# Self attention of a decoder layer: scores in their own PSUM banks, residuals one step earlier

## The edit

The PSUM map of self attention is laid out anew: scores get half of banks 2 and 3, transposes and queries share bank 0, keys and the output projection share bank 1, and the values share bank 2 with scores. Waits follow: the scores of tile i no longer wait for merged heads but for the evicted values of the tile, the values wait for the mask of the tile before, the weighing waits for the merged heads of the tile before it, keys wait for the residual of an earlier tile, and the output projection waits for evicted keys. The residual of tile i-2 is done in step i, behind the sums and reciprocals, in place of that of tile i-3 in the middle of the step; its store to x1 moves with it. The reciprocals now stand ahead of the merging in every step. The products of weights at the end of the sweep use banks 0, 2 and 3.

```diff
@@ -46,14 +46,6 @@
     return 0 <= t < NT
 
 
-def self_finished(i, p):
-
-
-    if i < NT - 1:
-        return [(i - 3, 1 - p)] if live(i - 3) else []
-    return {NT - 1: [(NT - 4, 1 - p), (NT - 3, p)], NT: [(NT - 2, p)], NT + 1: [(NT - 1, p)]}.get(i, [])
-
-
 def last(t):
 
     return t == NT - 1
@@ -252,11 +244,13 @@
 
 
 
-        a_t = bank[1][:, E:2 * E].rearrange("p (k t) -> p k t", k=KT)
-        a_qp = bank[1][:, 0:E].rearrange("p (f t) -> p f t", f=KT)
-        a_vp = bank[0][:, E:2 * E]
-        a_kp = bank[2][:, 0:E].rearrange("p (f t) -> p f t", f=KT)
-        a_y = bank[3][:, 0:E]
+        a_t = bank[0][:, E:2 * E].rearrange("p (k t) -> p k t", k=KT)
+        a_qp = bank[0][:, 0:E].rearrange("p (f t) -> p f t", f=KT)
+        a_vp = bank[2][:, E:2 * E]
+        a_kp = bank[1][:, 0:E].rearrange("p (f t) -> p f t", f=KT)
+        a_y = bank[1][:, E:2 * E]
+
+        a_s = banks[:, 2:4, 0:E]
         heads = quad[:, :, 0:P].rearrange("p n (g j l) -> p n g j l", g=KT, j=2)
 
 
@@ -304,6 +298,7 @@
 
 
         product_kinds = [("ternary", 0), ("gamma", 0), ("keys", 0)] + [("queries", g) for g in range(4)] + [("values", g) for g in (1, 0, 3, 2)]
+        product_banks = (0, 2, 3)
 
         product_turns = {(NT - 1, 0): range(0, 3), (NT - 1, 1): (3, 4), (NT, 1): (5, 6)}
         block = ctx.enter_context(nc.Block())
@@ -412,8 +407,8 @@
                     load_x(i + 3, 1 - p)
                 load_weights(i)
                 load_weights_late(i)
-                for t, parity_t in self_finished(i, p):
-                    store_x1(t, parity_t)
+                if live(i - 2):
+                    store_x1(i - 2, p)
 
             sweep(step_a)
 
@@ -651,7 +646,7 @@
 
             def product_out(n):
                 eng.wait_ge(products_ps, n + 1)
-                src = bank[n % 3] if n < 7 else quad[:, (n - 7) % 2, :]
+                src = bank[product_banks[n % 3]] if n < 7 else quad[:, (n - 7) % 2, :]
                 kind, g = product_kinds[n]
                 if kind == "ternary":
                     out_t, src = wff_t[:, :, :], src[:, 0:E].bitcast(BF16).rearrange("p (k n) -> p k n", k=KT)
@@ -799,6 +794,7 @@
                 if t == 0:
                     eng.wait_ge(in_wqkv[2], 16)
                 need(eng, a_v, t)
+                need(eng, a_masked, t)
                 for k in range(KT):
                     final = eng.matmul(a_vp, xt[:, p, k, :], wqkv[:, k, 2 * E:3 * E], start=k == 0, stop=k == KT - 1)
                 final.then_inc(a_v_ps, 1)
@@ -807,6 +803,8 @@
                 eng.wait_ge(a_xt, t + 1)
                 if t == 0:
                     eng.wait_ge(in_wqkv[1], 16)
+
+                need(eng, a_x1, t - 3)
                 project_xt(t, p, a_kp, KT, a_k, a_k_ps)
 
             def scores_a(t, p):
@@ -814,14 +812,15 @@
                 eng.wait_ge(a_k, t + 1)
 
 
+
                 need(eng, a_masked, t)
-                need(eng, a_o, t - 1)
+                eng.wait_ge(a_v, t + 1)
                 eng.sem_inc(pe_begun, 1)
 
                 for g in range(2):
                     for n in range(NPT):
                         for u in range(2):
-                            final = eng.matmul(quad[32 * n:32 * n + 32, u, g * P:g * P + P],
+                            final = eng.matmul(a_s[32 * n:32 * n + 32, u, g * P:g * P + P],
                                               qt[rows[u], p, g, 32 * n:32 * n + 32],
                                               kx[rows[u], p, g, :, 32 * n:32 * n + 32],
                                               start=True, stop=True)
@@ -829,7 +828,8 @@
 
             def weigh_a(t, p):
 
-                eng.wait_ge(a_masked, upto(t + 2))
+
+                need(eng, a_o, t)
                 eng.wait_ge(a_v, t + 1)
                 eng.wait_ge(a_pt, t + 1)
                 eng.sem_inc(pe_begun, 1)
@@ -845,6 +845,7 @@
             def project_a(t, p):
                 eng.wait_ge(a_o, t + 1)
                 need(eng, a_x1, t)
+                eng.wait_ge(a_k, upto(t + 4))
                 if t == 0:
                     eng.wait_ge(in_wout, 16)
                 for k in range(KT):
@@ -853,14 +854,16 @@
 
             def product(n, heads_of=range(4)):
                 kind, g = product_kinds[n]
-                dst = bank[n % 3] if n < 7 else quad[:, (n - 7) % 2, :]
+                dst = bank[product_banks[n % 3]] if n < 7 else quad[:, (n - 7) % 2, :]
 
                 if n >= 7:
 
                     eng.wait_ge(k_out, 2)
                     need(eng, products, n - 1 if n >= 9 else 0)
                 elif n < 3:
-                    eng.wait_ge((a_v, a_q, a_k)[n], NT)
+                    eng.wait_ge((a_q, a_v, a_masked)[n], NT)
+                    if n == 1:
+                        eng.wait_ge(a_masked, NT)
                 else:
                     eng.wait_ge(products, n - 2)
                 if kind == "ternary":
@@ -905,7 +908,8 @@
 
                 eng.wait_ge(k_out, g + 1)
                 if g == 0:
-                    eng.wait_ge(a_x1, NT)
+
+                    eng.wait_ge(products, 6)
                 need(eng, kvn_out, g)
                 for j in range(GT):
                     final = eng.transpose(group_kvnp[:, g % 2, j, :], kall[rows[0], 0, GT * g + j, :], ident[rows[0], 0:KVC])
@@ -1200,7 +1204,7 @@
                 eng.wait_ge(a_s_ps, t + 1)
                 need(eng, a_diff, t - 1)
                 eng.tensor_tensor(sm[:, p, 0:512].rearrange("p (u h m) -> p u h m", u=2, h=HP),
-                                  quad[:, 0:2, 0:E].rearrange("p u (h m) -> p u h m", h=HP),
+                                  a_s.rearrange("p u (h m) -> p u h m", h=HP),
                                   causal[:, None, None, :].to_broadcast([P, 2, HP, L]), ALU.add).then_inc(a_masked, 1)
 
             def row_max(t, p, width, masked, done, half=None):
@@ -1247,8 +1251,6 @@
                 eng.tensor_tensor(own, own, k_sw[g][KVC:, :, :], ALU.add).then_inc(k_rot, 1)
 
             def step_a(i, p):
-                if i == NT - 1:
-                    residual_a(NT - 4, 1 - p)
                 if live(i):
                     mask_a(i, p)
                     row_max(i, p, L, a_masked, a_max)
@@ -1258,19 +1260,17 @@
                     statistics(0, p, xall[:, 0, :], x_in[p], nth(0, p), stat, mv, a_stat, a_mean, a_xh)
                 if live(i + 2):
                     standardise(i + 2, p, xall[:, i + 2, :], mv, rstd, xh, a_rstd, a_xt_ps, i + 1, a_xh)
-                for t, parity_t in self_finished(i, p):
-                    if t != NT - 4:
-                        residual_a(t, parity_t)
                 if live(i + 3):
                     statistics(i + 3, 1 - p, xall[:, i + 3, :], x_in[1 - p], nth(i + 3, 1 - p), stat, mv, a_stat, a_mean, a_xh)
+                if i == NT - 1:
+                    residual_a(i - 2, p)
                 if live(i):
                     sums(i, p, L, a_exp, a_sum)
-                if i == NT - 1:
                     reciprocals(i, p, a_sum, a_rec)
+                if live(i - 2) and i != NT - 1:
+                    residual_a(i - 2, p)
                 if live(i - 1):
                     merge_heads(i - 1, 1 - p)
-                if live(i) and i < NT - 1:
-                    reciprocals(i, p, a_sum, a_rec)
                 setup_a(i)
 
             eng.wait_ge(fills, 4)
```

## What the kernel has to compute

```python
x = x + self_attention(layernorm(x))        # x: (32, 64, 256); 16 heads of 16, causal over the first axis (32)
x = x + cross_attention(layernorm(x), ctx)  # latent keys and values, rotary parts, a window by segment id
x = x + feed_forward(layernorm(x))          # ternary weights, quantised rows, then * gamma * scale + bias
```

```python
qkv = einsum('lne,fe->lnf', layernorm(x), w_qkv)
attn = softmax(where(causal, einsum('lnhd,mnhd->nhlm', q * 16**-0.5, k), -inf))
out = einsum('nhlm,mnhd->lnhd', attn, v).reshape(l, n, e) @ w_out.T
```

## Where the time went without the edit

| | before |
|---|---|
| median of 3 runs | 343.4 us (343.33 to 343.62) |
| profiled execution: time, span | 343.63 us, 341.6 us |
| granted TensorE clock over the span | 0.989 |
| PE, DVE, ACT, POOL busy | 317.8, 279.3, 155.4, 165.5 us |
| PE and DVE busy from 70 to 90 us | 18.02 and 15.77 of 20 us |
| start of the mask (L1202) in seven steps | 48.40, 54.19, 60.43, 66.21, 72.48, 78.42, 84.90 us |
| half of a weight (256 KB) issued at 80.98 us, with nothing just ahead of it: issue to landing | 2.9 us |
| half of a weight (256 KB) issued at 76.72 us, right behind a store and a load of 128 KB each | 5.9 us |
| issue of the x1 store (L392), and of the x load (L316) | 0.56 and 0.55 us |

### One profiled run, no edit

One profiled execution on the slowest core, in us unless ns is written; L12 is line 12 of the kernel. 1 busy time (PEld: TensorE's weight loads), 2 busy tenths in 40 slices (PEclk: granted clock), 3 DMA queues, 4 the chain that ended last, 5 costly groups with the idle time before them and its releaser, 6 DMA issues.

```text
span 341.6 us, 13173 instructions
## 1 busy us (share of the span) xinstructions
PE 317.8 (93%) x5488; PEld 267.2 (78%) x5488; DVE 279.3 (82%) x583; ACT 155.4 (45%) x327; POOL 165.5 (48%) x207
## 2 busy tenths in 40 slices
PE   8989898998999989899999999999999999999971
PEld 8777677876877468888988898898998998887750
DVE  1499887786866447889999999999999998998964
ACT  1666466564654763545245235325325424524420
POOL 1353544544434064885455464554654654544520
PEclk9999999999999999999999999999999999999995
DMA  5423344445341235344123213213303303302000
GB/s 138 137 63 85 103 141 135 136 133 140 102 124 43 68 80 126 80 94 102 46 76 94 48 49 95 65 33 94 82 17 93 93 12 71 79 17 64 2 33 31
DMA packets 23161, 27.52 MB, mean 81 GB/s; under 512 B 7680, under 2 KB 17984, under 8 KB 23104
## 3 DMA queue, kind: packets, MB, share of 16 engines
q1 hardware_dynamic: 22672, 26.61, 30.1%
q10 hardware_dynamic: 432, 0.09, 0.1%
HBM read 12.53 MB, written 4.19 MB: 49 GB/s over the span
## 4 chain that ended last, share of the span: by engine, by line
PE 58%; DVE 16%; DMA 10%; issue 7%; POOL 4%; ACT 3%; SPq 2%; POOLq 0%; DVEq 0%; ACTq 0%
PE banks L1050 15%; PE banks L968 14%; PE quad L989 8%; DMA xall<-x 8%; PE quad L1021 4%; PE quad L1003 4%; PE banks L955 3%; PE quad L948 2%; DVE rs L1212 2%; DVE xh L1195 2%; POOL pn L300 1%; DVE sm L1202 1%; PE banks L780 1%; DMA q_sw<-q_sin 1%; POOL sd L293 1%
## 5 line engine op out<-in xcount | busy, mean ns | idle before, releaser
L300 POOL TENSOR_TENSOR pn<-pe,ri 128x512 f32<-128x512 f32 (+1 forms) x32 | 46.4, 1450 | 53.8 <-DVE ri L1216 53.8
L293 POOL TENSOR_TENSOR sd<-sm,mx 128x512 f32<-128x512 f32 (+1 forms) x32 | 46.4, 1452 | 53.1 <-DVE mx L1208 52.9
L1050 PE MATMUL banks<-wvo,kx 128*128 128x256 f32 x256 | 61.7, 387 | 0.1
L683 ACT ACTIVATE pt<-quad 128x512 f32<-128x512 f32 x32 | 17.5, 595 | 86.9 <-PE quad L1003 86.9
L1050 PEld LDWEIGHTS banks<-wvo,kx 128*128 128x128 f32 x256 | 46.1, 190 | 5.6 <-ACT kx L702 0.3
L610 ACT ACTIVATE kx<-banks,parity 128x256 f32<-128x256 f32 x64 | 25.1, 476 | 27.5 <-PE banks L788 27.5
L968 PE MATMUL banks<-qct,wq_latent 96*128 96x128 f32 x256 | 34.0, 276 | 0.0
L989 PE MATMUL quad<-kall,qq 64*64 64x64 f32 x2048 | 33.7, 220 | 0.3 <-issue 0.3
L1212 DVE TENSOR_REDUCE rs<-pe 128x16 f32<-128x512 f32 (+2 forms) x33 | 30.2, 914 | 3.9 <-ACT pe L591 3.9
L989 PEld LDWEIGHTS quad<-kall,qq 64*64 64x64 f32 x2048 | 31.4, 135 | 2.4 <-issue 0.6
L788 PE MATMUL banks<-xt,wqkv 128*128 128x128 f32 x256 | 32.8, 281 | 0.5 <-ACT xt L579 0.5
(11 more groups left out here) (128 smaller groups left out, 574.7 us busy)
## 6 DMA issues: line engine op xcount, KB each, us to landing
q_sw<-q_sin SPq DMA_DIRECT2D x64, 128.0 KB, 2.3
xall<-x SPq DMA_DIRECT2D x16, 128.0 KB
x_dram<-x SPq DMA_DIRECT2D x16, 128.0 KB
qq<-w_o SPq DMA_DIRECT2D x8, 256.0 KB, 3.4
xall<-x_dram SPq DMA_DIRECT2D x16, 128.0 KB, 2.4
out<-res SPq DMA_DIRECT2D x16, 128.0 KB, 2.2
kall<-kall SPq DMA_DIRECT2D x8, 128.0 KB, 2.4
wqkv<-w_qkv_t SPq DMA_DIRECT2D x3, 256.0 KB, 5.2
```

The source lines that it names most:

```text
L293: eng.tensor_tensor(heads_in(sd, p, width, half), heads_in(sm, p, width, half), mx[:, p, some, None].to_broadcast([P, some.stop - some.sta ...
L300: eng.tensor_tensor(heads_in(pn, p, width, half), heads_in(pe, p, width, half), ri[:, p, some, None].to_broadcast([P, some.stop - some.sta ...
L1050: final = eng.matmul(b_y, ctxo[:, p, h, :], wvo[:, h, :], start=h == 0, stop=h == HP - 1)
```

## Expected

VectorE's work and the load of x were taken to set the 6.0 us steps alternately; ten gaining 0.2 us, five 0.4 us and some more were put at about 3 us, giving 340.6 us, range 336.8 to 347.5 us.

## Measured

Change in run time: +5.2%.

The changed kernel takes 361.32 us against 343.38 us: the ratio is 1.0519 (95% interval 1.0498 to 1.0541), 17.9 us more. The forecast was 340.6 us, with a range up to 347.5 us.

What follows compares the result with a forecast made beforehand.

Steps and rivals of the forecast that it cites:

- the wait for scores: Self attention sweep, VectorE before the mask: 0.86 us idle goes, about 0.45 returns waiting for exponentials, 0.4 us a step gained.
- the loop itself: Self attention sweep: landing, statistics, sums, reciprocals, residual, store issue, next load; 2.5 us plus the load, 5.8 us in all.
- the load's own time: Load of x in the self attention sweep: expected 3.3 us, against 5.35 to 5.88 us behind a half weight just issued.
- the sign: Whole kernel: faster by over 0.2% at 0.62, within 0.2% at 0.08, slower by over 0.2% at 0.30.
- a half weight alone: A load of half a step's weights with nothing ahead, which landed in 2.9 us; cited beside the 3.3 us expected for x.
- the bad case: Load of x still takes 4.2 us: loop 6.7 us, ten steps lose 0.7 us each, kernel 348.4 us; slower: 0.30.
- the 2 us of gain elsewhere: In the case for a slower kernel, the gain outside the ten steps with loads, taken off their loss.
- some steps more: Further steps where the loop doesn't bind, counted with ten gaining 0.2 us and five 0.4 us; about 3 us in all.

## Review

### Why the prediction was wrong

**The main cause.** The change put the residual, and with it the store of x1 and the load of x that is issued behind it, at the end of VectorE's step, after the sums. The chain residual, issue of the store, load, statistics, sums, reciprocals, residual then closes within one step. It was 2.55 us of VectorE and issue plus 5.38 us of load at the step looked at, and the steps with loads took 7.73 us in the mean in place of 6.07 us. That made the kernel 17.9 us slower, 361.32 us in place of 343.38 us. With the load issued ahead of the store in the changed kernel, and nothing else changed, it took 339.67 us. With only the store, and so the load behind it, made late in the kernel before, that kernel took 359.08 us, with none of the new PSUM map in it.

**Right in the main: the wait for scores.** It was said that VectorE's 0.86 us idle before each mask goes away and part of it comes back as a wait for the exponentials, 0.4 us net, and that TensorE allows little more. The wait went. With the load issued ahead of the store, so that it binds nothing, steps are 5.51 us, against 5.79 us between two masks of the kernel before whose statistics found their load landed: 0.3 us net. What comes back there is not a wait for the exponentials but 0.24 us a step for the output projection, as TensorE has no gap (busy 20.0 of 20 us from 50 to 70 us). The gain could not show in the changed kernel, where VectorE stood 26.3 us for loads.

**Right: the loop itself.** That a loop closes through the late store and the load behind it was forecast, with 2.5 us besides the load. It measured 2.55 us.

**Wrong: the load's own time, taken as 3.3 us.** This is the term that turned the sign: 3.3 us made a loop of 5.8 us, just under the steps of 6.0 us. The load took 5.0 to 5.4 us from the third one on, and the loop set steps of 7.73 us. Two readings were behind the 3.3 us, and both failed. First, the 5.35 to 5.88 us of the loads before were put down to a half weight of 256 KB queued just ahead. In the changed kernel that half weight is issued over 4 us earlier, and the load still took over 5 us. The 256 KB issued right behind the load don't matter either: with them moved to the middle of the step the kernel took 361.09 us. Second, the 2.9 us of a half weight alone were taken as a measure for 128 KB of x. But the load of x goes through another access pattern. Loading the same 128 KB as rows that lie together took 3.6 us, with the store still ahead in its old pattern, and the kernel 343.12 us. With the store in that pattern too the load took 3.0 us in the median and the kernel 337.59 us. So the pattern of 4 columns of 32 rows makes the load and the store ahead of it slow. With both as rows the loop is short enough and the small gain is there; with the load alone as rows the time is that of the kernel before.

In a stretch in which only the store and the load of x in columns were under way, the 16 DMA engines were busy 0.25 of the time and moved 52 GB/s; in one with loads of rows, 0.72 and 225 GB/s. What in the pattern does it is not shown: the outer dimension of 4 and the spacing of the DRAM addresses changed together, and no run has one without the other.

The Trainium skill ("DMA: Bandwidth & Descriptors", section "Why a DMA increments its semaphore by 16 and not by 1") says how many engines a copy is spread over: the largest number up to 16 that divides the slowest dimension of both sides. For a slowest dimension of 4 that is 4 of 16. The busy share of 0.25 agrees with it as far as it goes; no view here lists the engines one by one.

**Wrong with it: the bad case.** The case for a slower kernel allowed 4.2 us for the load, 6.7 us for the loop and 348.4 us in all, and the range ended at 347.5 us. With 5.2 us in the same sum the loop is 7.7 us, ten steps lose 1.7 us each, and less the 2 us of gain elsewhere the time would be 358.4 us. The first step with a load, which lost 3.4 us and not 1.7, is most of what is still missing. The direct evidence was there, in the five longest pieces of the chain of the kernel before, two of which, 5.35 and 5.88 us, stand among its rows ahead. The other three are (start, length, what):

```profile
29.02 4.19 DMA xall<-x
40.27 5.24 DMA xall<-x
52.05 5.49 DMA xall<-x
```

All but the first were issued behind a store and took 5.24 us or more, though the half weight ahead of them was 192 KB for one and 256 KB for the others. The first was issued 4.0 us ahead of any store and took 4.19 us, still well over 3.3 us. The half weight ahead was taken to explain the four, and the store and the pattern were not priced.

**A slip in the sum.** Ten steps that gain 0.2 us and five that gain 0.4 us make 4.0 us, and "some steps more" come on top; the forecast took about 3 us in all. It changes nothing of the sign.

**Why the kernel before was not hit.** There the load was issued in the middle of a step and needed in the middle of the next, so that the loop spanned two steps (chain of the kernel before: start, length, what):

```profile
57.56 0.44 DVE stat L1187
...
63.47 0.56 SPq L392
...
64.08 5.35 DMA xall<-x
...
69.45 0.44 DVE stat L1187
```

From the late statistics at 57.56 us to the store at 63.47 us are 5.9 us; with 0.6 us for the issue and 5.35 us of load that makes 11.9 us for two steps, 5.9 us each, about the 6.07 us measured over nine. The loop was already on the edge, and 2.5 us of delay took a whole step out of it. This is a sum from the trace; the one run that bears on it is the kernel before with its store made late, 359.08 us.

### What to carry to other kernels

When an instruction is moved, look at what its queue issues behind it: a load in program order behind a store waits for the store's data too. Count over how many steps each loop through a transfer closes, and divide its length by that number. Take the time of a transfer from rows of the same transfer, in the same pattern and direction; one of other shape is no bound for it, however much larger it is.

### What the hardware showed unexpectedly

- The same 128 KB in rows of 1 KB, at the same place in the queue behind a store, took 5.0 to 5.4 us as 4 columns of 32 rows and 3.6 us as 128 rows that lie together. As columns it took 4.5 to 4.9 us with the store 0.6 us behind it, and 4.19 and 4.22 us in two loads, one in the kernel before and one in the same with its store late, that no store stood near (the next came 4 and 6 us behind).
- With a store of 128 KB in columns just ahead of it and not just behind it, the load took about 0.5 us more in the changed kernel; in the kernel before with its store late, loads behind a store took 4.7 to 5.2 us. A transfer of 256 KB just behind the load cost it nothing that shows.
- While only such a store and load were under way, the 16 DMA engines were busy 0.25 of the time and moved 52 GB/s.
- TensorE's granted clock fell to its lower level (1.2 GHz) for a while in the long steps: 0.51 from 70.2 to 71.8 us with the 256 KB of weights moved to the middle of the step, after TensorE had stood 2.25 us before 68.97 us. In the changed kernel TensorE had stood 2.12 us before its projections at 68.97 us, and from 71 to 75 us the clock was 0.68; the four matmuls of the values took 1.91 us in place of 1.03 us. None of it is on the chain of those steps, which runs through the load and VectorE.
